# Windowed attention: making the block-diagonal keys on GpSimd instead of VectorE

### Which function is being tuned?

```python
qkv = (xw @ p['qkv_w'].T + p['qkv_b']).reshape(B_, N, 3, NH, HD).transpose(2, 0, 3, 1, 4)
q, k, v = (qkv[0], qkv[1], qkv[2])
attn = jnp.einsum('bhnd,bhmd->bhnm', q * SCALE, k)
attn = attn + p['rpb'][rpi].transpose(2, 0, 1)[None]
...
attn = jax.nn.softmax(attn, axis=-1)
o = jnp.einsum('bhnm,bhmd->bhnd', attn, v).transpose(0, 2, 1, 3).reshape(B_, N, C)
```

### What does the change do?

The multiplication that makes `kbd` moves from VectorE's order of instructions to GpSimd's. There it stands ahead of the subtraction of the step before (for steps 1 to 3), and for the next strip's first step behind the strip's last probabilities. A wait on the scores that last read the buffer is added.

```diff
@@ -477,8 +477,25 @@
             TT = nc.gpsimd.tensor_tensor
 
             def body(layer, t, r):
-                n = (layer * NSTR + t * NR + r) * STEPS
+                g = layer * NSTR + t * NR + r
+                n = g * STEPS
+
+                def blockdiag(k):
+
+
+                    s, u = (k % STEPS), r + k // STEPS
+                    if s == 0:
+                        pool.wait_ge(k_kept, g + k // STEPS + 1)
+                    if not isinstance(n, int) or n + k > 1:
+                        pool.wait_ge(scores, n + k - 1)
+                    TT(kbd[s % 2][:],
+                       ks[u % 2][:, 2 * s * WT:2 * (s + 1) * WT].rearrange("p (i t) -> p i t", t=WT)
+                       .unsqueeze(2).broadcast_to([128, 2, 4, WT]),
+                       hm4[:].unsqueeze(1).unsqueeze(3).broadcast_to([128, 2, 4, WT]), ALU.mult).then_inc(kbd_ready, 1)
+
                 for k in range(STEPS):
+                    if exists(t, r) and k < STEPS - 1:
+                        blockdiag(k + 1)
                     if exists(t, r):
                         pool.wait_ge(max_ready, n + k + 1)
                         TT(s2[k % R][:], s1[k % R][:], mx[k % R][:].unsqueeze(2).broadcast_to([128, HW, WT]),
@@ -490,6 +507,8 @@
                             pool.wait_ge(transposed, 2 * (j - R) + 2)
                         TT(pn[i][:, :, 0:WT], ex[i][:], rc[i][:].unsqueeze(2).broadcast_to([128, HW, WT]),
                            ALU.mult).then_inc(probs, 1)
+                if exists(t, r + 1):
+                    blockdiag(STEPS)
 
             pool.wait_ge(consts_ready, 1)
             strips(pool, body)
@@ -538,16 +557,6 @@
                 n = g * STEPS
                 back, front = exists(t, r - 2), exists(t, r + 1)
 
-                def blockdiag(k):
-
-                    s, u = (k % STEPS), r + k // STEPS
-                    if s == 0:
-                        dve.wait_ge(k_kept, g + k // STEPS + 1)
-                    V.tensor_tensor(kbd[s % 2][:],
-                                    ks[u % 2][:, 2 * s * WT:2 * (s + 1) * WT].rearrange("p (i t) -> p i t", t=WT)
-                                    .unsqueeze(2).broadcast_to([128, 2, 4, WT]),
-                                    hm4[:].unsqueeze(1).unsqueeze(3).broadcast_to([128, 2, 4, WT]), ALU.mult).then_inc(kbd_ready, 1)
-
                 def add(k):
                     if not exists(t, r):
                         return
@@ -577,8 +586,6 @@
 
                 add(0)
                 peak(0)
-                if exists(t, r):
-                    blockdiag(1)
                 total(0)
 
                 if back:
@@ -591,14 +598,10 @@
                     dve.wait_ge(pre_affine, g + 2)
                     V.tensor_scalar(x[(r + 1) % 4][:], f_pa[:], col(PEG), col(PENB), ALU.mult, ALU.add).then_inc(x_ready, 1)
                 peak(1)
-                if exists(t, r):
-                    blockdiag(2)
                 total(1)
 
                 add(2)
                 peak(2)
-                if exists(t, r):
-                    blockdiag(3)
                 total(2)
 
                 add(3)
@@ -626,9 +629,6 @@
                     dve.wait_ge(projected, g)
                     V.scalar_tensor_tensor(x[(r - 1) % 4][:], B[0][:, 0:SC], vf[:, layer, 3:4], x[(r - 1) % 4][:],
                                            ALU.add, ALU.add).then_inc(res_added, 1)
-                if front:
-                    blockdiag(4)
-
             strips(dve, body)
 
 
```

### What does the profiler show before the change?

The page is one execution under the profiler, slowest core; times in us unless marked ns, Lnnn a source line. Parts: engine busy times, 40 slices in busy tenths (PEclk is TensorE's granted clock), DMA queues, the critical chain, the costliest instruction groups (busy, mean ns, idle before and its releaser), DMA issues.

```text
span 8623.3 us, 307873 instructions
## 1 busy us (share of the span) xinstructions
PE 7287.9 (85%) x109729; PEld 4576.7 (53%) x109729; DVE 6231.3 (72%) x30668; ACT 5139.2 (60%) x15592; POOL 2741.9 (32%) x3800
## 2 busy tenths in 40 slices
PE   7888888788888844677777777777999999999998
PEld 4555555455555521455554555545666666666665
DVE  6777777677777755666666666666888888888886
ACT  6777777677777754444444444444666666666664
POOL 4555555455555500000000000001444444444443
PEclk9999999899999966555555555555888888888887
DMA  0000000000000034100000000000111111111110
GB/s 22 12 12 12 12 12 12 16 19 20 21 19 21 19 96 135 31 11 11 11 11 10 11 10 11 11 11 19 30 29 30 30 30 30 30 30 30 29 29 25
DMA packets 610241, 208.48 MB, mean 24 GB/s; under 512 B 426976, under 2 KB 609424, under 8 KB 609696
## 3 DMA queue, kind: packets, MB, share of 16 engines
q1 hardware_dynamic: 609824, 202.09, 9.4%
HBM read 98.30 MB, written 103.55 MB: 23 GB/s over the span
## 4 chain that ended last, share of the span: by engine, by line
PE 46%; DVE 7%; ACT 4%; issue 2%; DMA 0%; POOL 0%; SPq 0%; DVEq 0%; POOLq 0%; ACTq 0%
PE g_G L1075 33%; DVE g_N L1384 5%; PE m_U L1145 5%; ACT g_rz L1253 4%; PE m_Y L1145 4%; PE m_A L1145 4%; DVE g_zh L1390 2%; PE m_B L1182 0%; PE m_B L1214 0%; DVE m_hm L1488 0%; DVE g_zh L1393 0%; DVE g_zh L1391 0%; ACT m_hg L1316 0%; PE m_B L1145 0%; DMA g_ident<-consts 0%
## 5 line engine op out<-in xcount | busy, mean ns | idle before, releaser
L1075 PE MATMUL g_G<-g_zh,g_wz 128*128 128x16 f16 (+1 forms) x28503 | 1607.9, 180 | 630.7 <-DVE g_zh L1390 613.2
L1075 PEld LDWEIGHTS g_G<-g_zh,g_wz 128*128 128x128 f16 x28503 | 1220.5, 104 | 1456.6 <-DVE g_zh L1390 1269.8
L1253 ACT ACTIVATE g_rz<-g_G 128x32 f32<-128x32 f32 x3168 | 634.0, 200 | 2263.8 <-PE g_G L1075 2261.3
L1075 PE MATMUL g_G<-g_zn,g_wh 128*128 128x16 f16 (+1 forms) x28503 | 1587.4, 178 | 0.0
L1384 DVE TENSOR_TENSOR_SCAN g_N<-g_rz,g_G 128x32 f32<-128x32 f32 x3168 | 724.8, 229 | 1069.0 <-ACT g_rz L1253 985.2
L1075 PEld LDWEIGHTS g_G<-g_zn,g_wh 128*128 128x128 f16 x28503 | 1174.9, 102 | 167.6
L484 POOL TENSOR_TENSOR s<-s,mx 128x784 f32<-128x784 f32 x512 | 866.5, 1692 | 945.2 <-DVE mx L568 916.6
L1255 ACT ACTIVATE g_omz<-g_rz,g_half_s 128x16 f32<-128x16 f32 x3168 | 974.8, 308 | 102.9
L1558 POOL TENSOR_TENSOR m_dif<-m_fw,m_rv 128x256 f32<-128x256 f32 x99 | 72.1, 728 | 3030.2 <-DVE g_h L1401 3030.2
L491 POOL TENSOR_TENSOR pn<-ex,rc 128x784 f32<-128x784 f32 x512 | 771.8, 1507 | 468.2 <-DVE rc L576 468.2
L1075 PE MATMUL g_G<-g_x,g_wi 128*128 128x128 f16 x3564 | 817.3, 301 | 0.0
(11 more groups left out here) (234 smaller groups left out, 13483.6 us busy)
## 6 DMA issues: line engine op xcount, KB each, us to landing
hist<-g_h SPq DMA_DIRECT2D x396, 64.0 KB, 2.0
m_res<-resid SPq DMA_DIRECT2D x198, 64.0 KB, 1.9
m_rv<-hist SPq DMA_DIRECT2D x396, 32.0 KB, 2.1
m_fw<-hist SPq DMA_DIRECT2D x396, 32.0 KB, 2.0
out<-m_y SPq DMA_DIRECT2D x198, 64.0 KB, 1.6
tok<-xo SPq DMA_DIRECT2D x64, 196.0 KB, 2.0
b_x<-tok SPq DMA_DIRECT2D x56, 224.0 KB, 3.1
resid<-b_res SPq DMA_DIRECT2D x56, 224.0 KB, 2.0
```

The costliest lines, as they stand in the source:

```text
L1075: return nc.tensor.matmul(dst, a, b, start=start, stop=True, skip_group_check=True)
L1253: A(rz[:, :, :, 1], RZ[u][:, :, j, :], ACT.Tanh, scale=0.5 * unscale).then_inc(rz_ready, 1)
```

### How long did it take before?

| | |
|---|---|
| time, median of 3 runs | 8626.75 us (8620.35 to 8627.91) |
| the profiled execution's own time | 8625.18 us |
| its span | 8623.3 us |
| busy in the span: TensorE, VectorE, ScalarE, GpSimd | 7287.9, 6231.3, 5139.2, 2741.9 us |
| first attention layer, 100 to 1500 us: the same | 1250.4, 1068.0, 1107.9, 748.4 us |
| second attention layer, 1610 to 3000 us: the same | 1209.1, 1061.8, 1061.2, 788.9 us |
| granted TensorE clock in these two stretches | 1.00 and 0.99 of full speed |

### Faster or slower?

New time over old: 1.0078, so slower.

The changed kernel takes 8696.15 us (median; 8693.26 to 8697.27) against 8624.6 us for the kernel before: ratio 1.0078, 95% interval 1.0065 to 1.0092, so 71 us or 0.8% slower. That lies inside the range that was forecast.

What follows compares the result with a forecast made beforehand. The prediction took TensorE to set the pace in the two attention layers. About 0.45 us a strip over 128 strips gave about +58 us, the other three multiplications nothing: 8685 us, slower, range 8645 to 8735 us.

Steps and rivals of the forecast that it cites:

- The path: At a strip's end in attention, TensorE waits for the next strip's first masked keys; the other three multiplications count nothing.
- The size of the step: First masked keys wholly behind GpSimd's last probabilities: scores start 0.32 to 0.50 us later, about 0.45 us with hand-over.
- The term: Later scores at each strip's start in both attention layers: about 0.45 us a strip, about +58 us over 128 strips.
- the sum: Later score starts added over 128 attention strips, about +58 us, with no slack on TensorE to absorb them.
- The way to the other side: Strip's end: freed VectorE brings last probabilities 0.9 us earlier, ending TensorE's 0.5 us key wait; about 8565 us; faster 0.09.

### Why was the prediction right?

**The path.** The forecast said that TensorE sets the pace and that of the four multiplications moved only the one for the next strip's first step is on the path. That held: with that one alone put back on VectorE and the other three left on GpSimd, the kernel took 8613.7 us, against 8625.4 before the change and 8696 with it. VectorE then works 182 us less than before the change (6231.3 to 6048.9), and that brings 0.13%.

**The main cause** is the place of that multiplication in GpSimd's order. Behind the strip's last probabilities it cannot start until these 1.50 us are done, though its keys are there 0.6 us before they start. In the median of 128 strips the scores come 2.45 us after these probabilities begin instead of 2.07, so 0.38 us later. With the same multiplication on the same engine, but ahead of those probabilities, the kernel took 8578.0 us, 0.5% less than before the change: neither the engine nor its 845 ns is at fault. The later keys make up 42.7 of the 71 us as longer waiting of TensorE, and through its clock, told below, some 27 more.

**The size of the step.** The forecast put the delay at about 0.45 us a strip, from an estimate of 0.75 to 0.93 us for GpSimd's multiplication. It took 0.845 us, inside that estimate, and the delay was 0.38 us; the wait for the keys grew by 42.7 us in all (75.0 to 117.7), where the forecast had 58. The term was some 15 us too large.

**What the sum lacked.** The forecast counted the wait alone, as if the matmuls behind it kept their durations. They did not. TensorE's idle time before the scores grew from 0.56 to 0.94 us in most strips, and behind it, in 19 of 126 strips, the granted clock stood at 0.50 for some 3 us, the lower of TensorE's two levels (1.2 and 2.4 GHz); a step's scores then took 1.33 us instead of 0.89. TensorE was busy 27.2 us longer for the same work. With one matmul of constants put into the idle time, and the keys as late as ever, these long matmuls went and the time fell from 8696 to 8655.7 us, of which about 12 us is that the scores then start 0.09 us a strip sooner. So the total of 71 us, near the forecast of 58, is a smaller wait and an unforeseen clock: the direction and the path were reasoned rightly, but that the size came so near is partly luck, two errors of opposite sign.

The Trainium skill, "TensorE: Matmul & The Clock Gate", section "HAM oscillation — how this bites in real kernels", describes a kernel whose waits for DMA last several microseconds, and in which TensorE starts the next stretch of work behind each at the lower clock. The effect agrees with the granted clock of 0.50 here, against 1.00 further on in the same strip; but the wait ahead of it was only 0.94 us, which that section does not cover, and it happened behind some of these waits and not behind each.

**The way to the other side** was that a freed VectorE would end the sums, and so the last probabilities, some 0.9 us earlier. The traces show no such thing: these probabilities start 1.2 us after ScalarE begins to write the keys in 104 of 128 strips before the change, and in 104 after it. VectorE's order stands still at an earlier sum of the same strip, which waits for an exponential that ScalarE does late. That sum in one strip before the change, and in one after it (the bracket is VectorE's wait):

```profile
1415.92 0.97 DVE L574 TENSOR_REDUCE sm<-ex 128x16 f32<-128x784 f32 x1 [3.12 <-ACT ex L404]
1402.17 0.97 DVE L583 TENSOR_REDUCE sm<-ex 128x16 f32<-128x784 f32 x1 [3.68 <-ACT ex L404]
```

The wait is 0.56 us longer, about as long as one multiplication that VectorE no longer does (0.557 us): what it saved became waiting.

### What carries over to other kernels?

When work moves to an engine that has time to spare, its place in that engine's order can matter more than its duration: here two positions of the same 845 ns differ by 118 us. Count what the bottleneck engine waits for at that point, and then two more things: whether the longer idle time lowers TensorE's clock behind it, and which wait comes next when this one goes (here, with the keys made ahead of the probabilities, the transposes' wait for ScalarE's copies grew from 6.2 to 47.0 us, nearly all of it in the second layer). Taking 182 us of work from VectorE, which waited in any case, brought 0.13%.

### What did the runs show of the hardware?

In this kernel idle time of under 1 us was followed by a lower TensorE clock. With a wait of mostly 0.56 us ahead of a strip's first scores none of 126 of them ran at a granted clock near half; with one of mostly 0.94 us 19 did (waits of 0.84 to 0.95 us, one of 1.77); with the wait filled by a matmul it was one, at the head of the second layer, and not behind such a wait. Why these strips and not the others was not tried.

Two elementwise instructions, one on VectorE and one on GpSimd, held each other up here. VectorE's multiplication of two SBUF tensors took 554 ns at best and up to 1737 ns when GpSimd's probabilities were under way. GpSimd's subtraction took 1.75 us where that multiplication overlapped it, and its mean fell from 1692 to 1501 ns when all multiplications had moved to GpSimd itself. This is why VectorE's shorter instruction had so small a lead: it ended 0.43 us behind the end of the probabilities in one strip before the change, and GpSimd's longer one ends 0.80 us behind it after (medians 0.42 and 0.80). The Trainium skill, "SBUF — State Buffer", section "Who interferes with whom", says that a VectorE instruction with two SBUF inputs contends with a GpSimd instruction that reads SBUF; the 1737 ns at most, against 554 ns at best, agree.
